# Projecting queries and keys once per pair of images and spreading them over partitions by DMA, in a vision transformer block on eight cores

### Which function is being tuned?

```python
# per image: 196 patches of 3 x 14 x 14 pixels -> 196 tokens + a class token, width 128
tokens = jnp.einsum('bsd,hd->bsh', patches, W) + b
h = jnp.concatenate([cls, tokens], axis=1) + pos
# 8 heads, d_k = 16, on y = layernorm(h)
Q = jnp.einsum('bnd,hdk->bhnk', y, q_proj) + q_bias
K = jnp.einsum('bnd,hdk->bhnk', y, k_proj) + k_bias
V = jnp.einsum('bnd,hdk->bhnk', y, v_proj) + v_bias
P = softmax(jnp.einsum('bhqk,bhmk->bhqm', Q, K) / 4.0)
h = h + heads_joined(jnp.einsum('bhqm,bhmk->bhqk', P, V)) @ out_w.T
# feed-forward on z = layernorm(h), with lower triangular weights
h = h + jnp.einsum('bct,st->bcs', gelu(jnp.einsum('bct,st->bcs', z, tril(W1)) + b1), tril(W2)) + b2
```

### Which lines change?

- For the last six of the eight pairs, queries and keys are projected once each (one product of 128x400 for all eight heads instead of two). ScalarE rounds the result into `q_high` or `k_high`, and VectorE writes the remainder into `q_low` or `k_low`. Ten DMAs per pair on the SyncE queue, each 64 partitions by 400 values, spread these four tiles over the alternate partitions of the tiles that the scores read. The pattern of partitions inside a head and the weights' layout follow. The row for the maximum is set once, in one buffer of the three by `maximum_rows`; a masking on GpSimd per pair is no longer made.
- The first two pairs keep the doubled projection, and are now worked image by image (before: only the first pair).
- The first transfers: one colour plane of the first image, the token rows and the constants go by the ScalarE queue; the hops of the first four images move from the ScalarE queue to the SyncE queue, and stand between the loads there. The four packs of the front are shared out anew.
- From the fifth image on, the transposed maxima go to the bank `QKV` and no longer to `PV`.
- The gelus of pairs 2 and 3 now stand side by side, as those of 0 and 1, and of 4 and 5, already did.
- All five lists of the engines are written anew. There are nine warm-up products before and after.

```diff
+FRONT = 2
+ALONE = 2 * FRONT
...
-        q_sub = sb("q_sub", [128, G, 2, W], F32R)
-        q_hl = [sb(f"q_hl{p}", [128, 2, G, W], F32R) for p in range(NQ)]
-        k_hi = [sb(f"k_hi{p}", [128, 2, G, W], F32R) for p in range(NQ)]
-        k_raw = sb("k_raw", [128, G, 2, W])
-        k_lo = [sb(f"k_lo{p}", [128, 2, G, W], F32R) for p in range(NQ)]
+        q_sub = sb("q_sub", [128, G, W], F32R)
+        k_raw = sb("k_raw", [128, G, W])
+        q_high, q_low, k_high, k_low = [
+            sb(s, [128, 2 * W], F32R) for s in ("q_high", "q_low", "k_high", "k_low")]
+        q_hl = [sb(f"q_hl{p}", [128, G, 2, W], F32R) for p in range(NQ)]
+        k_hi = [sb(f"k_hi{p}", [128, G, 2, W], F32R) for p in range(NQ)]
+        k_lo = [sb(f"k_lo{p}", [128, G, 2, W], F32R) for p in range(NQ)]
...
+        def max_bank(i):
+            return PV if i < ALONE else QKV
...
             def load_image(n, m):
-                for c in range(C):
-                    p = (BASE if n < 2 else ROWS) * m + PATCH * c
-                    sp.dma_start(raw_of(n)[p:p + PATCH, :].rearrange("p (i w) -> p i w", w=IMG),
+                if n > NR and m == 0:
+                    sp.wait_ge(packed_pool, pool_packs(n - NR))
+                    if n - NR == 1:
+                        sp.wait_ge(packed_act, ALONE + 1)
+                        sp.wait_ge(packed_dve, 3)
+                for c in range(0, C, 1 if n or m else 2):
+                    p = (ROWS if n >= FRONT else BASE) * m + c
+                    sp.dma_start(raw_of(n)[p:p + ROWS - C + 1:C, :].rearrange("p (i w) -> p i w", w=IMG),
                                  x[2 * n + m, c, :, :].rearrange("(i p) w -> p i w", p=PATCH),
-                                 ).then_inc(first_in[n][m] if n < 2 else pixels_of(n)[0], 16)
-
-            def load_pair(n):
-                if n > NR:
-                    sp.wait_ge(packed_pool, pool_packs(n - NR))
-                if n - NR == 1:
-                    sp.wait_ge(packed_dve, 6)
-                    sp.wait_ge(packed_act, 4)
-                load_image(n, 0)
-                load_image(n, 1)
+                                 ).then_inc(pixels_of(n)[0] if n >= FRONT else first_in[2 * n + m], 16)
+
+            def hop_first(i):
...
+                if i == 0:
+                    sp.wait_ge(blank_set, 1)
+                n, m = divmod(i, 2)
+                second = ((packed_dve, 1), (packed_pool, 2), (packed_pool, 4), (packed_act, 4))[i]
+                for s, done in ((2, (packed_act, i + 1 + i // 3)), (1, second)):
+                    sp.wait_ge(*done)
+                    sp.dma_start(patches[n][m][ROWS * s:ROWS * (s + 1), 0:blocks(s), :],
+                                 packed[n][BASE * m:BASE * m + ROWS, s, 0:blocks(s), :]).then_inc(first_hopped[i], 16)
 
...
+            def spread(slots, slot, high, rows, odd, done):
+                sp.dma_start(slots[high:128:2, slot, :, :].rearrange("p m t -> p (m t)").bitcast(F32),
+                             rows[odd:128:2, :].bitcast(F32)).then_inc(done, 16)
+
+            def spread_q(n):
+                sp.wait_ge(q_high_ready, n - 1)
+                upto(sp, score_t_done, 8 * (n - NQ + 1))
+                for g in range(G):
+                    spread(q_hl[n % NQ], g, 0, q_high, g, q_spread)
+                sp.wait_ge(q_low_ready, n - 1)
+                for g in range(G):
+                    spread(q_hl[n % NQ], g, 1, q_low, g, q_spread)
+
+            def spread_k_high(n):
+                sp.wait_ge(k_high_ready, n - 1)
+                upto(sp, score_t_done, 8 * (n - NQ + 1))
+                for g in range(G):
+                    spread(k_hi[n % NQ], g, 0, k_high, g, k_high_spread)
+                    spread(k_hi[n % NQ], g, 1, k_high, g, k_high_spread)
+
+            def spread_k_low(n):
+                sp.wait_ge(k_low_ready, n - 1)
+                if n < NQ:
+                    sp.wait_ge(rows_set, 1)
+                for g in range(G):
+                    spread(k_lo[n % NQ], g, 0, k_low, g, k_low_spread)
...
+            load_image(0, 0); load_image(0, 1); hop_first(0); load_image(1, 0); load_qkv(); hop_first(1)
+            load_image(1, 1); hop_first(2); load_ffn(); hop_first(3); load_image(2, 0); load_image(2, 1)
+            load_image(3, 0); load_image(3, 1); hop(2, 0); hop(2, 1); hop(2, 2); load_image(4, 0); load_image(4, 1)
+            hop(3, 0); hop(3, 1); hop(3, 2); spread_q(2); spread_k_high(2); spread_k_low(2); load_image(5, 0)
+            load_image(5, 1); hop(4, 0); hop(4, 1); hop(4, 2); spread_q(3); spread_k_high(3); spread_k_low(3)
+            load_image(6, 0); load_image(6, 1); hop(5, 0); hop(5, 1); hop(5, 2); spread_q(4); spread_k_high(4)
+            spread_k_low(4); load_image(7, 0); load_image(7, 1); hop(6, 0); hop(6, 1); hop(6, 2); spread_q(5)
+            spread_k_high(5); spread_k_low(5); hop(7, 0); hop(7, 1); hop(7, 2); store(0); store(1); spread_q(6)
...
+            maximum_rows(); pack_share(0, 0); pack_share(1, 1); pack_share(2, 0); inverse_deviation(0, 0, 0)
+            pack_share(2, 1); inverse_deviation(0, 0, 1); keep_k_lo(0, 0); keep_k_lo(1, 0); keep_k_lo(0, 1)
+            inverse_deviation(0, 1, 0); keep_k_lo(1, 1); pack(2, 0); pack(2, 1); pack(2, 2); pack(3, 0)
+            inverse_deviation(0, 1, 1); pack(3, 1); keep_k_lo(0, 2); keep_k_lo(1, 2); pack(3, 2); keep_k_lo(0, 3)
+            pack(4, 0); pack(4, 1); inverse_deviation(0, 2); normalise(0, 2); keep_k_lo(1, 3); pack(4, 2)
...
+            def keep_q_high(n):
+                act.wait_ge(q_done, ALONE * G + n - 1)
+                upto(act, q_spread, 64 * (n - 2))
+                nc.scalar.activation(q_high[:, :], QKV[:, 0:2 * W], ACT.Identity, bias=qb_all).then_inc(q_high_ready, 1)
+
+            def keep_k_high(n):
+                act.wait_ge(k_done, ALONE * G + n - 1)
+                upto(act, k_high_spread, 64 * (n - 2))
+                nc.scalar.activation(k_high[:, :], QKV[:, 0:2 * W], ACT.Identity, bias=kb_all).then_inc(k_high_ready, 1)
...
+            act.dma_start(first_raw[1:ROWS - 1:C, :].rearrange("p (i w) -> p i w", w=IMG),
+                          x[0, 1, :, :].rearrange("(i p) w -> p i w", p=PATCH)).then_inc(first_in[0], 16)
             act.dma_start(wtok_sb[:], wtok).then_inc(wtok_in, 16)
+            act.dma_start(rows_sb[:], token_rows).then_inc(rows_in, 16)
+            act.dma_start(consts_sb[:], consts).then_inc(consts_in, 16)
...
+            def keep_q_low(n):
+                dve.wait_ge(q_high_ready, n - 1)
+                upto(dve, q_spread, 64 * (n - 2))
+                nc.vector.scalar_tensor_tensor(
+                    out=q_low[:, :], in0=QKV[:, 0:2 * W], scalar=qb_all, in1=q_high[:, :].bitcast(F32),
+                    op0=ALU.add, op1=ALU.subtract).then_inc(q_low_ready, 1)
+
+            def keep_k_low(n):
+                dve.wait_ge(k_high_ready, n - 1)
+                upto(dve, k_low_spread, 32 * (n - 2))
+                nc.vector.scalar_tensor_tensor(
+                    out=k_low[:, :], in0=QKV[:, 0:2 * W], scalar=kb_all, in1=k_high[:, :].bitcast(F32),
+                    op0=ALU.add, op1=ALU.subtract).then_inc(k_low_ready, 1)
...
+            def project_q_twice(g, i):
+                pe.wait_ge(xhat_ready, i + 1)
+                pe.wait_ge(qkv_in, 16)
+                if g or i > 1:
+                    pe.wait_ge(q_hl_ready, first_nth(g, i) - 1)
+                at = columns(i % 2, W)
+                mm(first_q_bank(i)[:, at], wq_twice[g], xhat[:, at], start=True, stop=True).then_inc(q_done, 1)
+
+            def project_k_twice(g, i):
+                pe.wait_ge(xhat_ready, i + 1)
+                pe.wait_ge(qkv_in, 16)
+                if g or i > 1:
+                    pe.wait_ge(k_raw_ready, first_nth(g, i) - 1)
+                at = columns(i % 2, W)
+                mm(first_k_bank(i)[:, at], wk_twice[g], xhat[:, at], start=True, stop=True).then_inc(k_done, 1)
+
+            def project_q(n):
+                pe.wait_ge(xhat_ready, ln_count(n + 1))
+                mm(QKV[:, 0:2 * W], wq_sb, xhat[:, :], start=True, stop=True).then_inc(q_done, 1)
+
+            def project_k(n):
+                pe.wait_ge(q_low_ready, n - 1)
+                mm(QKV[:, 0:2 * W], wk_sb, xhat[:, :], start=True, stop=True).then_inc(k_done, 1)
 
             def project_v(n):
...
+            warm_up(9); embed_image(0); turn_xhat(0, 0, 0); embed_image(1); project_k_twice(0, 0)
+            project_q_twice(0, 0); project_q_twice(1, 0); turn_xhat(0, 0, 1); project_k_twice(1, 0)
+            project_k_twice(0, 1); project_q_twice(0, 1); scores(0, 0); embed_image(2); project_q_twice(1, 1)
+            scores(0, 1); project_k_twice(1, 1); embed_image(3); scores(0, 2); project_v(0); scores(0, 3)
+            turn_xhat(0, 1, 0); project_q_twice(0, 2); project_k_twice(0, 2); scores(1, 0); project_q_twice(1, 2)
+            project_k_twice(1, 2); transpose_max(0); both(1, 1, 0, 0); both(1, 2, 0, 1); turn_xhat(0, 1, 1)
```

(100 more changed lines are left out.)

410 lines of the change are left out of this document (192 added, 218 removed).

### What did one profiled run look like?

The page is one execution under the profiler, slowest core; times in us unless marked ns, Lnnn a source line. Parts: engine busy times, 40 slices in busy tenths (PEclk is TensorE's granted clock), DMA queues, the critical chain, the costliest instruction groups (busy, mean ns, idle before and its releaser), DMA issues.

```text
span 239.5 us, 5379 instructions; the slowest of 8 cores (233.6 to 239.5 us)
## 1 busy us (share of the span) xinstructions
PE 202.2 (84%) x2092; PEld 150.4 (63%) x2092; DVE 158.5 (66%) x346; ACT 123.4 (52%) x182; POOL 118.2 (49%) x132
## 2 busy tenths in 40 slices
PE   6800936958899999999999999999998968987964
PEld 3300925934696878777767877887685646765552
DVE  4342298475537597987796978787888787581351
ACT  2222031232425545646588565665898746955240
POOL 1303017497417789988966271736447128026220
PEclk9975695985599999999999999999999999998575
DMA  5999999999942399992032200000011000020011
GB/s 113 123 130 144 146 127 160 132 175 154 172 70 59 110 120 163 130 151 62 3 106 64 59 3 3 0 3 1 3 35 36 3 0 3 0 70 0 3 34 34
DMA packets 16780, 17.38 MB, mean 73 GB/s; under 512 B 1638, under 2 KB 14526, under 8 KB 16756
## 3 DMA queue, kind: packets, MB, share of 16 engines
q1 hardware_dynamic: 16168, 15.51, 39.1%
q10 hardware_dynamic: 588, 1.53, 3.4%
HBM read 8.56 MB, written 1.61 MB: 43 GB/s over the span
## 4 chain that ended last, share of the span: by engine, by line
PE 65%; DMA 8%; POOL 7%; ACT 6%; issue 6%; DVE 6%; ACTq 0%; SPq 0%; DVEq 0%; POOLq 0%
PE EMB L639 14%; PE ST L744 11%; PE PV L791 9%; PE QKV L690 5%; PE QKV L700 5%; DMA patches<-packed 5%; DMA first_raw<-in_x 3%; PE PV L802 3%; PE FFN L822 3%; POOL x_tok L303 3%; PE QKV L706 3%; ACT probs L404 2%; POOL packed L288 2%; PE FFN L678 1%; PE FFN L836 1%
## 5 line engine op out<-in xcount | busy, mean ns | idle before, releaser
L541 DVE TENSOR_REDUCE row_max<-SA 100x4 fp32r<-100x792 f32 x64 | 62.7, 979 | 21.3 <-PE SA L733 20.7
L404 ACT ACTIVATE probs<-ST 100x800 f32<-100x800 f32 x62 | 51.9, 837 | 26.4 <-PE ST L744 26.0
L639 PE MATMUL EMB<-wtok_sb,patches 126*100 126x128 f32 x300 | 42.5, 297 | 13.9 <-DMA patches<-packed 13.9
L639 PEld LDWEIGHTS EMB<-wtok_sb,patches 126*100 126x100 f32 x300 | 39.1, 186 | 18.1 <-issue 16.6
L303 POOL TENSOR_SCALAR x_tok<-h_tok,moments,rstd 100x128 f32<-100x128 f32 x56 | 43.7, 793 | 1.4
L744 PE MATMUL ST<-q_hl,k_hi 32*100 32x200 f32 x248 | 33.5, 298 | 4.4 <-ACT probs L404 3.0
L744 PEld LDWEIGHTS ST<-q_hl,k_hi 32*100 32x100 f32 x248 | 20.7, 164 | 20.1 <-ACT probs L404 7.2
L288 POOL COPY packed<-raw 84x980 f32<-84x980 f32 (+1 forms) x18 | 31.7, 1784 | 0.0
L294 POOL TENSOR_TENSOR rstd<-var,neg_half 100x4 f32<-100x4 f32 (+1 forms) x18 | 17.2, 958 | 25.1 <-DVE var L494 24.9
L733 PE MATMUL SA<-k_hi,q_hl 32*100 32x198 f32 x256 | 28.5, 301 | 1.0 <-DVE row_max L541 1.0
L311 POOL TENSOR_SCALAR k_lo<-k_raw,consts_sb 128x400 fp32r<-128x400 f32 (+1 forms) x18 | 11.5, 638 | 34.2 <-DVE k_raw L521 34.1
(11 more groups left out here) (109 smaller groups left out, 311.2 us busy)
## 6 DMA issues: line engine op xcount, KB each, us to landing
raw<-in_x SPq DMA_DIRECT2D x42, 150.1 KB
patches<-packed SPq DMA_DIRECT2D x24, 164.1 KB
patches<-packed SPq DMA_DIRECT2D x12, 131.2 KB
out<-out_sb SPq DMA_DIRECT2D x14, 98.0 KB
first_raw<-in_x SPq DMA_DIRECT2D x6, 150.1 KB
patches<-packed ACTq DMA_DIRECT2D x4, 164.1 KB
patches<-packed ACTq DMA_DIRECT2D x4, 131.2 KB
qkv_sb<-in_qkv_weights SPq DMA_DIRECT2D x1, 320.0 KB, 12.9
```

Of the source, the lines that this page charges most:

```text
L404: nc.scalar.activation(probs[i % 2][:, kt, 2 * half:2 * half + 2, :], score_t_banks(unit)[0:T, :, 0:G * W], ACT.Exp, scale=DK ** -0.5)\
L541: nc.vector.reduce_max(row_max[i % 2][:, qt, 64 * half:64 * half + 64].rearrange("p (b c) -> p b c", b=2)[:, :, DK:DK + G], SA[0:T, :, 0:G ...
L639: last = mm(embed_bank(n, m)[0:T, c:c + D], patches[n % 2][m][0:rows, t, tt * T:(tt + 1) * T], wtok_sb[0:rows, t, :], start=t == 0, stop=t ...
```

### How fast was the old version?

| | |
|---|---|
| time, median of 3 runs | 240.73 us (238.93 to 244.81) |
| time of the profiled execution | 241.31 us |
| its span, slowest of 8 cores | 239.5 us (others from 233.6 us) |
| TensorE matmul (PE) busy | 202.2 us, 84% |
| VectorE (DVE) busy | 158.5 us, 66% |
| ScalarE (ACT) busy | 123.4 us, 52% |
| GpSimd (POOL) busy | 118.2 us, 49% |
| DMA | 17.38 MB, 16,780 packets |
| granted TensorE clock, mean | 0.895 |

### What happened to the run time?

New time over old: 1.027, so slower.

| | before | after |
|---|---|---|
| time, median (range) | 241.32 us (238.93 to 244.81, 4 runs) | 247.57 us (245.33 to 247.85, 4 runs) |
| ratio to the kernel before, 95% interval | | 1.027 (1.016 to 1.038) |
| profiled execution: time; spans of the 8 cores | 241.31 us; 233.6 to 239.5, mean 235.6 | 247.50 us; 231.8 to 244.4, mean 239.0 |
| TensorE matmul busy, slowest core | 202.2 us | 205.7 us |
| VectorE, ScalarE, GpSimd busy | 158.5, 123.4, 118.2 us | 151.8, 115.8, 112.7 us |

A forecast was written before the change was run, and what follows sets the result against it. The prediction took TensorE to bound the kernel where work is removed. From 240.7 us it took 10.4 us for removed projections and 3 us for the front, and added 2.5 us of waits: about 230 us, range 222 to 238 us.

The forecast's parts named there:

- what leaves TensorE's list there leaves the time: In the two middle windows TensorE is busy all 20.00 us at full clock, so work removed there shortens the time.
- Added DMAs: 60 spreads, 6.1 MB, about 7 us a pair: hidden for late pairs, 2 to 3 us of waits at pairs 2 and 3.
- The removed products: Query and key projections of six pairs: two fewer each, 12 x 0.87 = 10.4 us off the time.
- The front: Start of the kernel: first embedding 3 to 8 us earlier, half lost again to transfers and packs; about 3 us gained.
- The strongest way to the other side: Each of six pairs waits 2.5 us for spreads at first scores, front gives nothing: 245 us; slower by over 2% 0.07.

### Why was the prediction wrong?

The prediction was 230 us, from 222 to 238, at 0.79 for faster. Measured were 247.6 us, 2.7% slower (95% interval 1.6 to 3.8%). Five later executions of the same kernel scattered from 241.1 to 251.6 us, so that size is uncertain.

- **Main cause.** TensorE's granted clock fell to one half where it had been whole. In the kernel before it is 1.00 on all eight cores from 75 to 215 us; in the changed kernel it is 0.69 to 0.91 from 195 to 215 us on all, 0.50 on one from 180 us on, and it falls around a stall at 95 us on four. With 19 idle products strewn over the tail (and a wait for the bank that they write), the clock stayed at 1.00 there and the kernel took 241.9 us. With the image loads also issued ahead of the spreads it stayed at 1.00 in the middle, and the kernel took 236.1 us, 2.6% faster than before. So about 12 us (11.5 by the medians, 13 or 5.2% by the ratios) were lost to the stall and the clock, more than everything that the change gained.
- **The step that failed** is "what leaves TensorE's list there leaves the time", in two ways. First, the sum had no term for the granted clock: it took the full clock of the middle windows as given, for a list with less work and a new order. From 75 to 190 us TensorE is busy for 113.0 to 113.4 us on each core before and for 106.7 to 108.7 us after, and with the stall at 95 us the clock fell on four cores; in the tail it fell on all eight, at 180 to 207 us, where the kernel before held it to 218 us and longer. This alone was more than the whole gain. Second, even where the clock held, part of what left the list did not leave the time. From the first scores of image 2 to those of image 12 the kernel before takes 105.7 us on every core, the changed one with the idle products and the loads ahead of the spreads 104.5 us. Nine projections are gone there, but TensorE stands idle for 4.3 us against 0.9 to 1.0.
- **What ties the fall in the tail to the removed work is not shown.** With the 12 products put back in the changed kernel and nothing else, the clock was still 0.50 to 0.91 from 195 to 215 us on all eight cores. And the tail of the changed kernel is not looser than it was: from the first scores of image 12 to those of image 15 TensorE is idle for 2.8 us of 24.7, against 3.4 us of 26.7 before.
- **Added DMAs.** The prediction priced the spreads by volume (7 us for a pair at 151 GB/s, hidden but for 2 to 3 us at the first scores of pairs 2 and 3). In the changed kernel TensorE waited for a spread on no core. The cost was issue time in a list that is worked in order: 22 DMAs took SyncE 18.0 us, the hops of pair 4 went out 15 us after their pixels were packed, and its embedding waited 0.6 to 3.6 us. The size of the wait, 2 to 3 us, was near, by luck: the place and the mechanism were not those named, and the fall of the clock with the stall was not foreseen. With the loads ahead of the spreads, and every byte still moved, that wait was gone and the kernel took 243.2 us. The Trainium skill, page "DMA: Bandwidth & Descriptors", section "Issuing engines are not separate DMA queues", says that issuing from several engines saves only the sequencer's time, "usually small relative to the DMA itself". Here a spread took 0.58 us to issue against 2.0 us from issue to landing (medians), and 22 DMAs issued in a row made the wait, so the sequencer's time did count; issuing the spreads from another engine was not tried.
- **The removed products**, 10.4 us in the sum. The term was too large: in the kernel with the idle products and the loads ahead of the spreads, issuing each of the 12 projections twice cost 7.2 us by the medians, 7.8 by the ratios (243.3 against 236.1 us). 0.87 us is how long a projection is busy, but products overlap: the one behind an added projection starts 0.67 us after it, and 12 x 0.67 = 8.0 us. With single projections TensorE waited 4.9 us for other engines between 64 and 180 us, with doubled ones 3.5 us, and in the kernel before 0.7 us. Most of the gaps of the new lists are thus not left by the missing products.
- **The front**, about 3 us in the sum, from 3 to 8 of which half was to be lost again. The first embedding came 7.9 us earlier (15.93 against 23.86 us), and the first scores of image 2 came 6 to 7 us earlier (medians of 63.2 us in the changed kernel and 63.6 us in the one with the idle products and the loads ahead of the spreads, against 69.9). In the latter the cores were 7 us ahead at image 6 (105.1 against 112.3 us) and 6.7 us at the end (mean span 228.9 against 235.6 us). The front was worth more than the sum gave it, and is nearly all of what that kernel gained.
- **The strongest way to the other side** (the spreads late for all pairs, 245 us) had nearly the time of the result, and another cause. Its chance of 0.07 was too small: it named one way to lose, and had no term for the clock.

What stays open: what exactly brings the clock down in the tail. On the slowest core no single gap between 187 us and the fall is longer than 1 us, and the kernel before has a window with less busy time (3.69 of 5 us, from 195 to 200 us) without a fall. That idle products hold the clock up is shown; the rule is not. That the new order of the lists brings the fall is a guess which no run here separates. Why TensorE waits more in the middle with the new lists was not separated either. The gelus side by side were not tried alone.

### What carries over to other kernels?

A full granted clock is not given: when TensorE's list is changed, read the clock again, stretch by stretch and core by core, and where it falls try to fill TensorE's gaps: 19 short idle products took 3.2% off the changed kernel here. Price a product that is to go by the distance from its start to the next product's start (0.67 to 0.77 us here), not by its busy time (0.87 us), and look for the waits that take its place. Count added DMAs in issue time on the list that carries them, and put what TensorE needs next ahead of what comes free late. When the metric is the slowest of eight, a loss that strikes some cores harder counts for more than its mean: the mean span rose by 3.4 us, the slowest by 4.9 us.

### What did the runs show of the hardware?

- Adding work made a kernel faster: 19 products more, 241.9 us in place of 247.6.
- The kernel before falls to half clock too, but at 218 to 222 us. In the changed kernel it is 180 to 207 us, behind a tail in which TensorE is idle for less time (2.8 us against 3.4 us between the first scores of images 12 and 15).
- With only the loads moved ahead, which takes away the stall at 95 us, the clock in the tail still fell, and on more cores early: 0.60 to 0.67 from 180 to 195 us on four, where the changed kernel has 0.50 on one and 0.89 on one. This is one execution of each, and a second one of the changed kernel has 0.55 and 0.56 on two, so it may be chance.
- A float32 projection of 128x400 at full clock is busy for 0.83 to 0.94 us, but the next product starts earlier: 0.77 us after its start in the median of the kernel before, 0.67 us where the projection was issued twice in a row.
- Cores that run the same program on like data differ in when their clock falls: in one execution of the changed kernel, one core lost 4.8 us to it after 70 us and another 19.0 us.
